# Second layer's cross attention: scores in 64-key blocks, and a new order of the steps

**Profiler page.** The page is one execution under the profiler, slowest core; times in us unless marked ns, Lnnn a source line. Parts: engine busy times, 40 slices in busy tenths (PEclk is TensorE's granted clock), DMA queues, the critical chain, the costliest instruction groups (busy, mean ns, idle before and its releaser), DMA issues. The chain is left out here.

```text
span 2891.1 us, 50438 instructions
## 1 busy us (share of the span) xinstructions
PE 2444.2 (85%) x15369; PEld 1304.0 (45%) x15369; DVE 2221.8 (77%) x3992; ACT 1425.7 (49%) x2759; POOL 1609.5 (56%) x1109
## 2 busy tenths in 40 slices
PE   7999599999999999999789974999970688688754
PEld 4444132222222232222256663999860355366643
DVE  6888677877888787877589957888866688577677
ACT  2111355555555555555334334888861344354455
POOL 1666577777777777777445532777767444200022
PEclk9999699999999999999878865999985899888866
DMA  5000001000000001000000004878853000000000
GB/s 174 1 0 0 23 25 32 22 22 22 22 22 22 22 22 32 23 22 11 0 1 0 0 15 179 276 260 265 264 154 95 8 0 0 1 1 0 1 8 22
DMA packets 57252, 149.77 MB, mean 52 GB/s; under 512 B 14624, under 2 KB 31072, under 8 KB 50912
## 3 DMA queue, kind: packets, MB, share of 16 engines
q0 software_dynamic: 14352, 88.49, 9.4%
q1 hardware_dynamic: 42832, 60.45, 7.1%
HBM read 119.74 MB, written 16.52 MB: 47 GB/s over the span
## 5 line engine op out<-in xcount | busy, mean ns | idle before, releaser
L943 ACT ACTIVATE xa0a_probs<-xa0a_score 128x512 f32<-128x512 f32 (+1 forms) x832 | 455.9, 598 | 412.5 <-PE xa0a_score L1036 411.7
L790 DVE TENSOR_REDUCE xa0a_part_max<-xa0a_wide 128x1 f32<-128x400 f32 (+1 forms) x1024 | 517.0, 565 | 159.9 <-PE xa0a_wide L1014 159.9
L741 POOL TENSOR_TENSOR xa0a_pool_added<-xa0a_pool_added,xa0a_probs 128x1024 f32<-128x1024 f32 x224 | 553.9, 2473 | 45.9 <-ACT xa0a_probs L943 31.9
L1047 PE MATMUL xa0a_value<-xa0a_probs,xa0a_values 128*64 128x512 f32 (+1 forms) x1664 | 443.1, 617 | 0.0
L1034 PE MATMUL xa0a_score<-xa0a_q_twice,xa0a_k_parts 128*128 128x512 f16 (+1 forms) x832 | 321.3, 386 | 10.7 <-ACT xa0a_probs L943 9.5
L1036 PE MATMUL xa0a_score<-xa0a_q_shift,xa0a_k_ones 128*128 128x512 f16 (+1 forms) x832 | 316.1, 380 | 0.0
L1034 PEld LDWEIGHTS xa0a_score<-xa0a_q_twice,xa0a_k_parts 128*128 128x128 f16 (+1 forms) x832 | 81.5, 98 | 357.7 <-ACT xa0a_probs L943 297.4
L741 POOL TENSOR_TENSOR xa0a_pool_added<-xa0a_probs 128x1024 f32<-128x1024 f32 x32 | 75.3, 2353 | 266.3 <-ACT xa0a_probs L943 266.3
L1869 PE MATMUL moep_made<-moep_x_t,moep_in_hi 128*128 128x256 f16 x1316 | 199.2, 274 | 4.4 <-issue 2.8
L1732 POOL TENSOR_TENSOR moep_hidden_lo<-moep_hidden,moep_hidden_hi 128x256 f16<-128x256 f32 x141 | 139.1, 999 | 61.4 <-ACT moep_hidden_hi L1764 60.7
L1014 PE MATMUL xa0a_wide<-xa0a_k_parts,xa0a_q_twice 64*128 64x401 f16 (+1 forms) x512 | 142.6, 342 | 18.4 <-DVE xa0a_part_max L790 12.8
(11 more groups left out here) (352 smaller groups left out, 5720.8 us busy)
## 6 DMA issues: line engine op xcount, KB each, us to landing
xa_kv<-in_ctx SPq DMA_DIRECT2D x32, 384.0 KB
lowered_rows<-moep_result SPq DMA_DIRECT2D x47, 256.0 KB
xa0a_q_twice<-xa_queries SPq DMA_DIRECT2D x64, 128.0 KB, 2.3
xa0f_tall<-in_fold_tall SPq DMA_DIRECT2D x16, 384.0 KB, 3.3
xa0a_q_shift<-xa_queries SPq DMA_DIRECT2D x32, 128.0 KB, 2.2
keep_x<-in_x SPq DMA_DIRECT2D x4, 512.0 KB
token_rows<-moer_rows SPq DMA_DIRECT2D x16, 128.0 KB, 1.7
keep_w_gating<-in_w_gating SPq DMA_DIRECT2D x1, 2048.0 KB, 13.4
```

Of the source, the lines that this page charges most:

```text
L741: nc.gpsimd.tensor_tensor(pool_added[:], so_far[:], probs[(c + j) % SLOTS][:], ALU.add).then_inc(pool_adds, 1)
L790: nc.vector.tensor_reduce(part_max[:, i // 4, i % 4:i % 4 + 1], wide[(FILLS + i) % RING][:, 0:n], AX_X, ALU.max).then_inc(wide_read, 1)
L943: nc.scalar.activation(probs[slot][0:rows, half * HALF_Q:(half + 1) * HALF_Q], score[half][0:rows, :], ACT.Exp).then_inc(probs_ready, 1)
L1047: last = nc.tensor.matmul(value[half * D_C:(half + 1) * D_C, :], values[j][0:n, c, :], probs[(c + j) % SLOTS][0:n, half * HALF_Q:(half + 1 ...
```

**Starting point.**

- median of 3 runs: 2897.7 us (2895.13 to 2903.94)
- the profiled execution: 2892.84 us, span in the trace 2891.1 us
- TensorE (PE) busy over the span: 2444.2 us, 85%
- VectorE (DVE) busy: 2221.8 us, 77%
- ScalarE (ACT) busy: 1425.7 us, 49%
- GpSimd (POOL) busy: 1609.5 us, 56%
- granted TensorE clock from 2300 to 2450 us: 1.00 of full speed

**Task.**

```python
x = x + _L1_xattn_ref(_layernorm(x, axis=-1), ctx_512, Wq, Wkv_expand, Wout)

def _L1_xattn_ref(q, latent_kv, Wq, Wkv_expand, Wout):
    B, S, H, NH, L = (2, 256, 256, 16, 64)
    HD = H // NH
    b, sq, _ = q.shape                       # 32, 64
    sk = latent_kv.shape[1]                  # 1601
    qp = q @ Wq.T
    kv = latent_kv @ Wkv_expand.T
    k, v = jnp.split(kv, 2, axis=-1)
    ...                                      # 16 heads of 16 features
    scores = jnp.einsum('bhqd,bhkd->bhqk', qh, kh) * inv_sqrt_d
    causal = jnp.tril(jnp.ones((sq, sk), dtype=bool))
    scores = jnp.where(causal, scores, jnp.finfo(scores.dtype).min)
    attn = jax.nn.softmax(scores, axis=-1)
    out = jnp.einsum('bhqk,bhkd->bhqd', attn, vh)
    return out.transpose(0, 2, 1, 3).reshape(b, sq, H) @ Wout.T
```

**Patch.** The scores of a tile are now made for each sequence against its own 64 keys: two units of 128 x 512 a tile instead of four groups, one for each half of the heads that lie in 64 rows. Each score product works on 64 x 64 of the array with 256 columns. ScalarE spreads the keys straight from the projection's result (four instructions with a scale by row), where GpSimd did it from a copy. The turning of the probabilities takes two heads at once; the sums of values work on 64-column blocks of the array, and values are laid out so that each head of a pair meets its own half. The weights are permuted on the host to match. The turning back of the sums, which closed the step "back", stands in the next step, after the query and key projection, and its copy stands first in ScalarE's step. VectorE does the first unit's shift ahead of the division of the tile before it; the scores of a tile are all made in its step "front".

```diff
@@ -1962,9 +1962,10 @@
     HEADS, D = 16, 16
     CHUNK_HEADS = P // D
     PAD = 32
-    STACK = P // PAD
-    GROUPS = HEADS // STACK
-    assert GROUPS == 4
+    QUARTER = SEQ // D
+    UNITS, UNIT_HEADS = P // SEQ, CD * QUARTER
+    UNIT_PAIRS, PAIRS = UNIT_HEADS // 2, HEADS // 2
+    assert UNITS * UNIT_HEADS == HEADS
     SCALE = float(D) ** -0.5
     MIX_HEADS = 32
     BESIDE = MIX_HEADS // TILES
@@ -1976,30 +1977,29 @@
         sb, ps, sem = room.sbuf, room.psum, room.sem
         both = lambda make, name, *args: [make(f"{name}{u}", *args) for u in range(2)]
         second = keep["second"]
-        wq_t, wkv_t, wout_t, head_rows = second["l1_wq"], second["l1_wkv"], second["l1_wout"], second["head_rows_16"]
+        wq_t, wkv_t, wout_t, quarter_rows = second["l1_wq"], second["l1_wkv"], second["l1_wout"], second["quarter_rows_16"]
         unseen = second["unseen_qk"][:].unsqueeze(1)
         latent, latent_now = sb("latent", [P, TILES, D_C]), both(sb, "latent_now", [P, D_C])
         moments = Moments(nc, room, keep)
         deviations = Deviations(nc, room, keep)
         xn, xn_t, latent_t = both(sb, "xn", [P, DIM]), sb("xn_t", [P, CD, P]), sb("latent_t", [D_C, P])
-        q_t, k_t = both(sb, "q_t", [P, CD, P]), both(sb, "k_t", [P, CD, P])
-
-        k_apart = both(sb, "k_apart", [P, HEADS, P])
-        v1 = both(sb, "v1", [P, HEADS, PAD])
-        scaled, probs = both(sb, "scaled", [P, STACK, P]), both(sb, "probs", [P, STACK, P])
-        top = sb("top", [P, STACK])
-        probs_t = [sb(f"probs_t{g}", [P, STACK, P]) for g in range(GROUPS)]
-        y_t = sb("y_t", [P, GROUPS, P])
+        q_t, k_apart = both(sb, "q_t", [P, CD, P]), both(sb, "k_apart", [P, QUARTER, CD, P])
+        v_apart = both(sb, "v_apart", [P, PAIR, PAIRS, 2 * PAD])
+        scaled = both(sb, "scaled", [P, UNIT_HEADS, SEQ])
+        probs = both(sb, "probs", [P, UNIT_HEADS, SEQ])
+        top = sb("top", [P, UNIT_HEADS])
+        probs_t = both(sb, "probs_t", [P, UNIT_PAIRS, P])
+        y_t = sb("y_t", [P, PAIRS // 2, P])
         inv_sum, att, att_t = sb("inv_sum", [P, HEADS, 1]), sb("att", [P, HEADS, D]), sb("att_t", [P, CD, P])
         turned, made_qk, made_v = ps("turned", [P, 512]), ps("made_qk", [P, 512]), ps("made_v", [P, 512])
-        score, probs_bank = both(ps, "score", [P, STACK, P]), ps("probs_turned", [P, STACK, P])
+        score, probs_bank = both(ps, "score", [P, CD, QUARTER, SEQ]), ps("probs_turned", [P, UNIT_PAIRS, P])
         y, end = ps("y", [P, 512]), ps("end", [P, 512])
         chunks = lambda a: a.rearrange("p (c n) -> p c n", c=CD)
         halves = lambda a: [a[:, n * DIM:(n + 1) * DIM] for n in range(2)]
         xn_turned, latent_turned = turned[:, 0:DIM], turned[0:D_C, DIM:DIM + P]
         q_made, k_made = map(chunks, halves(made_qk))
         v_made = made_v[:, 0:DIM]
-        y_made_t, y_made = y[:].rearrange("p (g n) -> p g n", g=GROUPS), y[:].rearrange("p (h d) -> p h d", h=HEADS)
+        y_made_t, y_made = y[:].rearrange("p (g n) -> p g n", g=PAIRS // 2), y[:].rearrange("p (h d) -> p h d", h=HEADS)
         att_turned_at, result = halves(end)
 
         rate = sb("rate", [P, MIX_HEADS])
@@ -2028,12 +2030,14 @@
         def _(pool):
             deviations.on_gpsimd(pool)
             for u in range(2):
-                last = nc.gpsimd.memset(v1[u][:], 0.0)
+                last = nc.gpsimd.memset(v_apart[u][:], 0.0)
             last.then_inc(cleared, 1)
             pool.wait_ge(cleared, 1)
             for u in range(2):
-                last = nc.gpsimd.memset(v1[u][:, :, D:D + 1], 1.0)
+                for e in range(2):
+                    last = nc.gpsimd.memset(v_apart[u][e * SEQ:(e + 1) * SEQ, :, :, e * PAD + D:e * PAD + D + 1], 1.0)
             last.then_inc(cleared, 1)
+            pool.wait_ge(cleared, 2)
             pool.wait_ge(loaded, 2 * DMA)
 
             order = Order(pool, pool_order)
@@ -2064,17 +2068,8 @@
             def step(back, front, ahead):
                 if ahead:
                     t, u = ahead
-
+                    pool.wait_ge(xt_ready, t + 1)
                     nc.gpsimd.tensor_copy(latent_now[u][:], latent[:, t, :]).then_inc(latent_ready, 1)
-                if front:
-                    t, u = front
-                    pool.wait_ge(made_kept, t + 2)
-                    for c in range(CD):
-                        shape = [P, CHUNK_HEADS, P]
-                        last = nc.gpsimd.tensor_tensor(k_apart[u][:, c * CHUNK_HEADS:(c + 1) * CHUNK_HEADS, :],
-                                                       k_t[u][:, c, :].unsqueeze(1).to_broadcast(shape),
-                                                       head_rows[:].unsqueeze(2).to_broadcast(shape), ALU.mult)
-                    last.then_inc(k_apart_ready, 1)
                 if back:
                     make_decay(*back)
                 if ahead:
@@ -2089,15 +2084,15 @@
             dve.sem_inc(scores_read, 2)
 
             def shift(t, u, g):
-                n = t * GROUPS + g
+                n = t * UNITS + g
                 dve.wait_ge(probs_ready, n + 1)
-                dve.wait_ge(scores_ready, n + 1)
-                nc.vector.scalar_tensor_tensor(scaled[g % 2][:], score[g % 2][:], SCALE,
-                                               unseen.to_broadcast([P, STACK, P]), ALU.mult, ALU.add
+                dve.wait_ge(scores_ready, t + 1)
+                nc.vector.scalar_tensor_tensor(scaled[g][:], score[g][:].rearrange("p c i n -> p (c i) n"), SCALE,
+                                               unseen.to_broadcast([P, UNIT_HEADS, SEQ]), ALU.mult, ALU.add
                                                ).then_inc(scores_read, 1)
                 dve.wait_ge(scores_read, n + 3)
-                order(nc.vector.tensor_reduce(top[:], scaled[g % 2][:], AX_X, ALU.max))
-                nc.vector.tensor_tensor(scaled[g % 2][:], scaled[g % 2][:], top[:].unsqueeze(2).to_broadcast([P, STACK, P]),
+                order(nc.vector.tensor_reduce(top[:], scaled[g][:], AX_X, ALU.max))
+                nc.vector.tensor_tensor(scaled[g][:], scaled[g][:], top[:].unsqueeze(2).to_broadcast([P, UNIT_HEADS, SEQ]),
                                         ALU.subtract).then_inc(shifted_ready, 1)
 
             def divide(t, u):
@@ -2118,67 +2113,74 @@
                     dve.wait_ge(xt_ready, t + 1)
                     deviations.normalise(xn[u][:], t).then_inc(xn_ready, 1)
                 if back:
-                    shift(*back, 1)
+                    shift(*back, 0)
                 if done:
                     divide(*done)
                 if back:
-                    for g in range(2, GROUPS):
-                        shift(*back, g)
+                    shift(*back, 1)
                 if done:
                     add_tile(*done)
-                if front:
-                    shift(*front, 0)
-
-            staggered(dve, step, 4, order, GROUPS + 2)
+
+            staggered(dve, step, 4, order, UNITS + 2)
             moments.finish(dve)
 
         @block.scalar
         def _(act):
             act.sem_inc(probs_ready, 2)
             act.sem_inc(probs_kept, 1)
-            act.sem_inc(made_kept, 1)
             nc.scalar.activation(rate[:], second["time_decay"][:], ACT.Exp).then_inc(rate_ready, 1)
             act.wait_ge(cleared, 2)
 
             def keep_probs(t, g):
-                act.wait_ge(probs_turned, t * GROUPS + g + 1)
+                act.wait_ge(probs_turned, t * UNITS + g + 1)
                 nc.scalar.copy(probs_t[g][:], probs_bank[:]).then_inc(probs_kept, 1)
 
             def exps(t, g):
-                act.wait_ge(shifted_ready, t * GROUPS + g + 1)
-                nc.scalar.activation(probs[g % 2][:], scaled[g % 2][:], ACT.Exp).then_inc(probs_ready, 1)
+                act.wait_ge(shifted_ready, t * UNITS + g + 1)
+                nc.scalar.activation(probs[g][:], scaled[g][:], ACT.Exp).then_inc(probs_ready, 1)
+
+            def spread_keys(u, quarters):
+                for i in quarters:
+                    last = nc.scalar.activation(k_apart[u][:, i, :, :], k_made, ACT.Copy, scale=quarter_rows[:, i:i + 1])
+                return last
 
             def step(done, back, front, ahead):
+                if done:
+                    act.wait_ge(y_t_ready, done[0] + 1)
+                    nc.scalar.copy(y_t[:], y_made_t).then_inc(y_t_kept, 1)
+                if front:
+                    t, u = front
+                    act.wait_ge(power_ready, t + 1)
+                    nc.scalar.activation(power[u][:], power[u][:], ACT.Exp, scale=-1.0).then_inc(decayed, 1)
+                    act.wait_ge(qk_made, t + 1)
+                    nc.scalar.copy(q_t[u][:], q_made)
                 if back:
                     exps(back[0], 0)
                 if front:
+                    spread_keys(front[1], (0, 1))
+                if done:
+                    act.wait_ge(att_turned, done[0] + 1)
```

(154 more changed lines are left out.)

**Forecast.** The prediction took TensorE's ordered stream to bound the second layer's cross attention. Its terms summed to 2.7 us a tile, 43 us over 16 tiles, less about 3 us, giving 2858 us, range 2838 to 2882 us.

**Effect.** The edit saved 2.5% of the run time.

| | before | after |
|---|---|---|
| median of four runs each | 2899.2 us | 2825.49 us (2825.02 to 2826.48) |
| ratio, 95% interval | | 0.9746 (0.9729 to 0.9763) |
| span of the profiled execution | 2891.1 us | 2824.7 us |
| the stage: from the variances of its normalisation to the start of the last added tile | 250.2 us | 171.6 us |
| of it, up to the first added tile | 43.6 us | 30.5 us |

The kernel is 73.7 us faster. The stage alone is 78.6 us shorter in the two traces: 13.1 us up to its first added tile and 65.5 us after it. The spans differ by less, 66.4 us, because in the execution traced after the change the stage began 8.2 us later and what follows it took 4.0 us longer.

What follows compares the result with a forecast made beforehand.

Steps and rivals of the forecast that it cites:

- I estimate that overlap saves somewhat less than half of the score work, 1.7 us.: Second layer's cross attention, TensorE: 16 quarter-array score instructions overlap, saving 1.7 us of 4.1 us a tile.
- TensorE's ordered stream bounds the stage before.: Second layer's cross attention: TensorE's work, about 12.3 us of each tile's 14.0, with 1.7 us of waits, sets the time.
- Waits shrink little, by 0.2 us.: TensorE's waits a tile: the copy ahead of the turning back runs beside the projection, saving 0.2 us in all.
- come behind a shift: Second layer's cross attention: quotients come behind a shift, set against the gain from the copy; no separate size given.
- the 4.1 us off VectorE: Second layer's cross attention: VectorE loses 4.1 us of work a tile as half of the score array goes.
- the 4.2 us off GpSimd: Second layer's cross attention: GpSimd loses 4.2 us a tile, the 2.12 us multiplications, twice.
- About 3 us lost for longer clearing and the first and last steps.: Around the stage's 16 tiles: longer clearing and latency of the first and last steps take about 3 us off the gain.
- Small terms.: TensorE's work a tile: turnings 1.3 us less, sums 0.2 us more, value projection in four pieces 0.3 us more.
- The strongest way to a slower kernel: Quarter blocks don't overlap, ScalarE's spreadings delay exponentials and copies: 14.6 us a tile, 2907 us; chance of slower 0.04.

**Why the prediction was too small.**

The forecast was 2858 us, in a range of 2838 to 2882 us; the kernel took 2825.49 us. The direction was right; the gain of 73.7 us was nearly twice the forecast 40 us.

**The main cause of the gain** is that TensorE's list for a tile became 3.83 us shorter (12.66 to 8.83 us of work by the windows), above all by score products on quarters of the array, four at a time, and that the work of VectorE and GpSimd fell with it, so that little else held TensorE up. A tile takes 9.70 us instead of 14.27. With the changed kernel's score products made on the whole array, the same number of instructions and columns, the scores of a tile took 3.73 us instead of 1.09 and the kernel 2865.86 us: 40.4 us of the gain came back. With VectorE's softmax passes doubled to their old number it took 2854.94 us: 29.4 us came back, in part because TensorE then waited 1.9 us a tile for quotients behind the added passes. With GpSimd's spreading added beside them the stage took 14.8 us more, 0.89 us a tile. With the late turning of the sums undone it took 10.1 us more, 0.46 us a tile, though the one time of that kernel, 2824.11 us, shows no loss. These amounts can't be added up to a split, since what one of them uncovers another hides.

The forecast added up 2.7 us a tile; 4.57 us were measured, and over 16 tiles the 1.87 us between them are 30 us. By busy time the scores gave 1.3 us a tile more than forecast, the waits 0.54, the sums 0.43 and the value projection 0.23; these overlap, so they add up to more than 1.87.

Step by step:

- *"I estimate that overlap saves somewhat less than half of the score work, 1.7 us."* This is the step that failed: the mechanism was right, its size was not. By busy time a tile's scores went from 4.09 to 1.09 us, 3.0 us less. Made one after another on the whole array they took 3.73 us, and that cost 2.64 us a tile: so overlap saved 2.64 us, not 1.7. I took the overlap of the sums' column blocks as a weak hint and halved it, though the trace of the kernel before showed a factor of 3 (0.053 us for an instruction of the sums against 0.159 us for one of the turnings, of 128 columns each). Score products that differ in rows and in columns of the array ran at 3.73 against 1.09 us, a factor of 3.4. The Trainium skill, "TensorEngine Tiling (Array Packing)", section "Tiling Modes", lists 64 x 64 as four tiles that work independently; the trace agrees. The price stood in the trace of the kernel before, in the stage behind this one, whose scores are made on blocks of 32 x 64 (groups over the whole execution, at a granted clock of 0.76 to 0.89 in that stage):

```profile
L2496 PE MATMUL tm_score<-tm_r_apart,tm_k_t 32*64 32x256 f32 x512 | 35.0, 386 | 4.3 <-DVE tm_att L2374 2.3 <-ACT tm_k_t L2444 1.9
```

  That is 0.068 us for an instruction of 256 columns, and 1.09 us for 16 of them, which is what the changed kernel's scores take.
- *TensorE's ordered stream bounds the stage before.* Only partly. In the kernel before, quarter products alone took 1.90 us a tile off the scores, but 0.86 us off the tile (14.27 to 13.41 us) and nothing off the kernel (2904.34 us against 2903.35), in which the granted clock then fell for a time. Taking away most of GpSimd's spreading, with TensorE's work unchanged, also took 0.85 us off. Two limits stood near each other, TensorE's list and the chain through VectorE's passes, ScalarE and back to TensorE; so neither alone could give the gain, and one change that lowers both could.
- *Waits shrink little, by 0.2 us.* TensorE's time without work went from 1.61 to 0.87 us a tile, 0.74 us less. The wait for the copy ahead of the turning back, 0.7 us a tile before, is gone. The wait for the quotients, which the forecast set against it because they "come behind a shift", is 0.28 us a tile; a shift stood ahead of them in the kernel before too, that of a tile's second group. I set the 4.1 us off VectorE and the 4.2 us off GpSimd down as work beside the path. Before, the multiplication on GpSimd stretched VectorE's subtraction from 0.69 us up to 2.157 us, and VectorE lay on the path part of the time: with most of that multiplication taken out the subtraction's mean fell from 1.132 to 0.716 us. The reduction stays within 0.685 to 0.687 us. The Trainium skill, "SBUF — State Buffer", section "Who interferes with whom", says that a VectorE instruction with two inputs from on-chip memory contends with a GpSimd instruction that reads that memory, over ports which the two share; the trace agrees, as the subtraction has two such inputs and the reduction one.
- *About 3 us lost for longer clearing and the first and last steps.* The clearing to zero did get longer (1.03 to 1.88 us), but the stage reached its first added tile 13.1 us sooner (30.5 against 43.6 us). From the variances to the first shift it took 15.7 us instead of 18.7. There, before, TensorE waited for GpSimd's spreading at half clock, as the timeline of the kernel before shows:

```profile
2264.60 0.50 PEld L2210 LDWEIGHTS xa_score<-xa_k_apart,xa_q_t 128*128 128x128 f32 x2 [4.00 <-POOL xa_k_apart L2074]
```

  The larger part lies behind it: from the first shift to the first added tile 14.8 us instead of 24.9, with two units to work off in place of four groups. With most of the spreading taken out of the kernel before, that kernel still needed 42.1 us up to its first added tile.
- *Small terms.* The turnings became 1.29 us a tile shorter, as forecast (1.3). The sums became 0.23 us shorter instead of 0.2 longer, and the value projection 0.07 us longer instead of 0.3.
- *The strongest way to a slower kernel: the quarter blocks don't overlap, and ScalarE holds exponentials back, 2907 us.* With products that can't overlap the kernel was still faster than before, 0.9889 (0.9853 to 0.9925), with 12.34 us a tile and not 14.6. ScalarE is 66% busy after the change.

What stays open: the scores of a whole tile made a step ahead, the turning of two heads at once, and the layout of the sums of values were not undone by themselves; what they gave is read from busy times alone.

**What to carry to other kernels.**

When a stage has two engines near their limits, changing one tells little: take the share of each from a kernel in which the other has been relieved. A change that relieves both can give more than the sum of its parts tried alone: here 0.86 and 0.85 us a tile alone, and 4.57 us for the whole change, which also halved the turnings and moved steps. Price products on disjoint quarters of the array as running beside one another, by the rows of a neighbouring stage that already does so if there is one; here such a row gave 1.09 us a tile, as measured. Busy work on an engine "off the path" still counts when it stretches an engine that is near it: look at the maximum of an instruction's duration, not only at its median.

**What the runs showed of the hardware.**

- Sixteen score instructions of 64 x 64 with 256 columns in float32 took 1.09 us a tile in place of 3.73 us on the whole array. In the next stage instructions of 32 x 64 with 256 columns took 0.068 us each as well.
- A VectorE subtraction of 128 x 512 in float32, with two inputs from on-chip memory, took 0.714 us in the mean, and 1.180 us once GpSimd multiplied beside it; the reduction of the same tile stayed at 0.686 us.
- With quarter scores alone in the old order the granted clock fell twice. TensorE was busy 3.32 of 5 us at a granted clock of 1.00 (2.4 GHz) from 2285 to 2290 us, and the clock was at 0.50 (1.2 GHz) from about 2291 to 2308 us, and again from about 2431 to 2448 us. Between the two, 3.23 of 5 us from 2320 to 2325 us was followed by no fall. The two falls stand beside 9.4 us more in the stage, which is most of what 0.86 us less a tile had gained; the kernel's time showed no gain (1.0019, 0.9995 to 1.0043). The mean granted clock over the kernel was 0.894 to 0.902 in all ten runs, against 0.906 to 0.912 for the kernel before.
